# A convolution that reads one shifted buffer, its weight fold on GpSimd, and a new order of the instruction streams

## The chip, the cores and the metric

The kernel runs on the 8 cores of one Trainium2 chip. Each core works on 8 of the 64 sequences and there is no exchange between cores. The metric is the device time in microseconds of the slowest core.

## The reference

The input is 64 signals of 2 x 4096 samples. A tokenizer makes 128 tokens of 64 channels from each, and two blocks of attention and mixture of experts follow. What matters here is the beginning:

```
h = maxpool8(relu(bn1(conv1d(x,  w1 (16,2,3),  pad 1))))   # 4096 -> 512 columns, 16 channels
h = maxpool4(relu(bn2(conv1d(h,  w2 (64,16,3), pad 1))))   # 512 -> 128 columns, 64 channels
h = gamma * softmax(q.T k) v + h                           # self attention over 128 columns
h = bn3(conv1d(h, w3 (128,64,4), stride 2, pad 1))
h = h + kv_attention(layernorm(h))
h = h + ffn(layernorm(h))      # rope attention, then a router with 8 SwiGLU experts, top 2
h = h + relu_attention(layernorm(h))
h = h + moe(layernorm(h))      # a router with 8 GELU experts, top 2
```

`bn(t) = (t - m) * g / sqrt(v + eps) + b` for each channel.

## The kernel before

A core holds its 8 sequences as two streams (u = 0 and 1) of 4 sequences, each stream as two pairs (p). After the first convolution all work is written once per stream as a Python generator, for each engine. `weave` interleaves the generators: the strings in `ORDER` say, instruction group by instruction group, which stream's next step the engine is given (2 is a third generator with the preparation of weights). Each engine executes its queue in that order and waits on semaphores. `KEEP_WARM` gives for 21 places in each stream a number of filler matmuls on zeros (`keep_warm`, L660), which write to a free bank and whose results are not used. `WARM_UP` (L620) and `WARM_ON` (L633) are fillers ahead of the first and behind the first convolution.

The start goes like this. ScalarE takes the square roots of the variances (L963, L965). DVE computes the folded factors (L1124 to L1143): `w1s` and `w2s` are the weights times g / sqrt(v), `tcol[2]` the bias that is left. TensorE runs convolution 1 (L628) as 8 matmuls of 48 rows; the two halves of the signal lie in partitions 0 to 47 and 64 to 111 and take turns. DVE takes the maximum over 8 columns (L1149) into `h1raw`, 128 partitions = 4 pairs x 2 sequences x 16 channels, 512 columns.

Convolution 2 contracts 96 rows: 3 taps x 2 sequences x 16 channels. So `h1c` holds, for each of the 4 pairs g = 2u + p, three copies of that pair's 32 partitions of `h1raw`, each shifted by one column, with bias and relu applied in copying (`spread`). This makes 12 copies of 32 partitions for each half of the columns. `SPREAD` deals them out: the first halves to ScalarE (7, L973) and GpSimd (5, L489), the second halves to DVE (9, L1155) and ScalarE (3). With its copies done each pair takes one matmul, `w2s` (96 x 128) by `h1c[:, g, 1:513]` (L670). The profile shows each such fp32 matmul as two records.

Then, per stream: DVE pools by 4 (L1264), ScalarE applies bias and relu (L991), TensorE projects q, k (L677) and v (L679), scores (L688), softmax on DVE and ScalarE (L1273, L1003, L1278, L1281), transpose, values, convolution 3 (L720). On GpSimd: products for the value weights (`wvg`, L478, from the pack "tok"), the masks, products for the rotary weights (`wrot`, L498, from "att"), and the splitting of the expert weights `w13` into a high and a low part (L508, L511, from "moe0"), between the streams' own operations: L544 (the k and v deviations), L551, L556, powers with exponent -0.5 (L538, L562, L581, L591), L577 (the product with ln2).

The SyncE queue issues the transfers in the order x (four quarters), "tok", "const", "att", "moe0", "moe1"; ScalarE's queue issues "conv".

Of the kernel before, what the change touches and what calls it, by code (L numbers as in the profile page):

```python
# [27 lines left out]
U = 2  # L28
# [27 lines left out]
SPREAD = "AAPAAPAAPAPP", "VVVVVAVVAVVA"  # L56

WARM_UP, WARM_ON = 12, 5
# [7 lines left out]
    "025414235230223151321",  # L66
    "050654043334320010403",
# [4 lines left out]
    "gpsimd": "20220021112022010101122222002110212222201211011210100011100101110111100000000",  # L72
    "tensor":
        "0011000011101001001100000000011001100111111111111110000000000000111111110010100010101111001110000010"
        "0010001101111011000001111111111111010001000000010001111011100111011100111011111100111000000111111011"
        "10000011000111111011111000001100000001110111110101000000000010000111111110000010011101000000",
    "scalar":
        "0010011010100011011001000001100001101111011011100010101110110110110010100111010001111001111111000000"
        "000",
    "vector":  # L80
        "0011002100101100000010001011011101111010010100111011000110000100100111121201011001100011101010001101"
        "1111001101010111010021111110211011100112101101010000000010011010111111100101100101000010000001121101"
        "011010100101110000000",
# [64 lines left out]
def build(nc, xtaps, srcs, out):  # L148
    ctx = ExitStack()
    with ctx:  # L150
# [3 lines left out]
        def sem(name):  # L154
            return ctx.enter_context(nc.semaphore(name))
# [34 lines left out]
        neg_half = sb("neg_half", [128, HB])  # L190
        table_in = sb("table_in", [128, 1])
# [9 lines left out]
        w2s = sb("w2s", [TAPS * 2 * C1, 128])  # L201
# [3 lines left out]
        h1c = sb("h1c", [TAPS * 2 * C1, U * PR, L1 + 2])  # L205
# [14 lines left out]
        b2rest = h1c[:, 0, 0:L1]  # L220
# [106 lines left out]
        h1c_act = sem("h1c_act")  # L327
        h1c_dve = sem("h1c_dve")
        h1c_pool = sem("h1c_pool")
# [82 lines left out]
        def spread(g, tap, part):  # L412

            rows, to = slice(32 * g, 32 * g + 32), slice(32 * tap, 32 * tap + 32)
            cols = slice(part * 128, part * 128 + 128)
            return (h1c[to, g, 2 - tap:2 - tap + L1].rearrange("p (h c) -> p h c", h=2)[:, :, cols],
                    h1raw[rows, :].rearrange("p (h c) -> p h c", h=2)[:, :, cols], tcol[2][rows, 0:1])

        taken = {}
        for part in range(2):  # L420
            for k, (g, tap) in enumerate((g, tap) for g in range(U * PR) for tap in range(TAPS)):
                taken[part, g, tap] = SPREAD[part][k]

        def copies(who, part):

            return [(g, tap) for g in range(U * PR) for tap in range(TAPS) if taken[part, g, tap] == who]

        def copied(who, g):

            first = len(copies(who, 0))  # L430
            return first + len([k for k in copies(who, 1) if k[0] <= g]) if copies(who, 1) else first
# [4 lines left out]
        def _(sp):  # L436
# [6 lines left out]
            for name in ("tok", "const", "att", "moe0", "moe1"):  # L443
                load(name)
# [16 lines left out]
        def _(pool):  # L461
            def weights():
# [17 lines left out]
                pool.wait_ge(pads_ready, 1)  # L480
                pool.wait_ge(fold_ready, 2)
                pool.wait_ge(conv1_pooled, NCH // 2)
                for k, (g, tap) in enumerate(copies("P", 0)):
                    dst, src, bias = spread(g, tap, 0)
                    if k == 0:
                        pool.wait_ge(value_fold, 1)
                    else:
                        pool.wait_ge(h1c_pool, k)
                    P.tensor_scalar(dst, src, bias, 0.0, ALU.add, ALU.max).then_inc(h1c_pool, 1)  # L489
                pool.wait_ge(landed["const"], 16)  # L490
                pool.wait_ge(h1c_pool, len(copies("P", 0)))
# [124 lines left out]
        def _(pe):  # L616
# [36 lines left out]
            def stream(u):  # L653
# [302 lines left out]
        def _(act):  # L956
# [10 lines left out]
            act.wait_ge(pads_ready, 1)  # L967
            act.wait_ge(fold_ready, 2)
            for part in range(2):
# [140 lines left out]
        def _(dve):  # L1110
# [3 lines left out]
            V.memset(h1c[0:32, :, 1:2], 0.0)  # L1114
            V.memset(h1c[64:96, :, L1:L1 + 1], 0.0)
# [7 lines left out]
            for at, end in ((0, C1), (C1, C1 + C2)):  # L1123
                fold.mark(V.reciprocal(srow[:, at:end], sroot[:, at:end]))  # L1124
                fold.wait()
                fold.mark(V.tensor_tensor(srowg[:, at:end], srow[:, at:end], packs["conv"][:, 128 + at:128 + end], ALU.mult))
                fold.wait()
                if at == 0:
                    V.tensor_tensor(w1s[:, :].rearrange("p (b c) -> p b c", c=C1),
                                    W["w1t"].rearrange("p (b c) -> p b c", c=C1),  # L1130
                                    srowg[:, 0:C1].unsqueeze(1).broadcast_to([128, B, C1]), ALU.mult).then_inc(fold_ready, 1)
            V.tensor_tensor(w2s[:, :].rearrange("p (b c) -> p b c", c=C2),
                            W["w2t"][0:TAPS * 2 * C1, :].rearrange("p (b c) -> p b c", c=C2),
                            srowg[0:TAPS * 2 * C1, C1:C1 + C2].unsqueeze(1).broadcast_to([TAPS * 2 * C1, 2, C2]), ALU.mult)
            dve.wait_ge(root_ready, 2)
            V.tensor_tensor(tcol[0][:, :], W["cb"], W["cm"], ALU.subtract)
            fold.mark(V.reciprocal(scol[1][:, :], scol[0][:, :]))
            fold.wait()
            fold.mark(V.tensor_tensor(scol[2][:, :], scol[1][:, :], W["cg"], ALU.mult))
            fold.wait()  # L1140
            fold.mark(V.tensor_tensor(tcol[1][:, :], tcol[0][:, :], scol[2][:, :], ALU.mult))
            fold.wait()
            V.tensor_tensor(tcol[2][:, :], tcol[1][:, :], W["cbe"], ALU.add).then_inc(fold_ready, 1)  # L1143

# [7 lines left out]
            dve.wait_ge(fold_ready, 2)  # L1152
# [105 lines left out]
            def stream(u):  # L1258
# [39 lines left out]
                dve.wait_ge(fold_ready, 2)  # L1298
# [262 lines left out]
def lay_out(a):  # L1561
# [16 lines left out]
    p = "L0_tok_"  # L1578
    L = constants()
    w1t, w2t = zeros(128, B, C1), zeros(128, 2, C2)  # L1580
    for tap in range(TAPS):
        for b in range(B):
            for at in ((tap * B + b) * 2, 64 + (tap * B + b) * 2):
                w1t[at:at + 2, b, :] = a[p + "w1"][:, :, tap].T
        for b in range(2):
            at = (tap * 2 + b) * C1
            w2t[at:at + C1, b, :] = a[p + "w2"][:, :, tap].T
    L["w1t"], L["w2t"] = w1t.reshape(128, -1), w2t.reshape(128, -1)
    for k, n in (("g1", C1), ("g2", C2), ("v1", C1), ("v2", C2)):
        L[k] = np.broadcast_to(a[p + k][None, :], (128, n))  # L1590
    wqk, bq, bk = zeros(128, 128), zeros(128, 1), zeros(128, 1)
    for b in range(2):
        wqk[C2 * b:C2 * b + C2, 32 * b:32 * b + CQ] = a[p + "wq"].T
        wqk[C2 * b:C2 * b + C2, 64 + 32 * b:64 + 32 * b + CQ] = a[p + "wk"].T
        bq[32 * b:32 * b + CQ, 0] = a[p + "bq"]
        bk[64 + 32 * b:64 + 32 * b + CQ, 0] = a[p + "bk"]
    L.update(wqk=wqk, bq=bq, bk=bk, wv=diag2(a[p + "wv"].T), bv=col(a[p + "bv"], 2))
    L["w3"] = np.concatenate([a[p + "w3"].transpose(1, 2, 0).reshape(C2, TAPS3 * 128)] * 2, axis=0)
    L["gamma"] = np.broadcast_to(a[p + "gamma"].reshape(1, 1), (128, 1))
    for k in ("b", "g", "be", "m", "v"):  # L1600
# [64 lines left out]
```

## Time and profile before

| | |
|---|---|
| median of 3 runs | 165.39 us (164.99 to 165.6) |
| profiled execution | 165.5 us, span of the slowest core 163.7 us |
| spans of the 8 cores | 161.2 to 163.7 us |
| busy on the slowest core | TensorE 144.0 (88%), DVE 125.4 (77%), ScalarE 70.1 (43%), GpSimd 57.2 (35%) |
| granted TensorE clock, mean of each core | 0.961 to 0.979 |

Engines in the rows: PE is TensorE's matmul, PEld its weight load, DVE VectorE, ACT ScalarE, POOL GpSimd, SP SyncE. The share of busy time is a mean over the whole span; fillers count as busy.

### The profile page before, as it was taken

To read this page: it belongs to the slowest core of one execution; us is meant where nothing else is said; L and a number is where in the kernel's file an instruction comes from. 1 tells how busy PE (TensorE), PEld (TensorE's weight loads), DVE (VectorE), ACT (ScalarE), POOL (GpSimd) and SP (SyncE) were. 2 spreads that over 40 slices of the span, in tenths; PEclk is the share of its full clock that TensorE was granted. 3 is DMA by queue.
4 is the path that set the end of the run, shared out by engine and by line. 5 is a ranking of instruction groups with operands and counts; after the bars stand their busy time and mean duration, and the time that the engine had idled before them with its cause. 6 is when DMAs were issued, how large, how long until landed. Compare 5 with 4: busy or idle time off the path is not lost.

```text
span 163.7 us, 2506 instructions; the slowest of 8 cores (161.2 to 163.7 us)
## 1 busy us (share of the span) xinstructions
PE 144.0 (88%) x870; PEld 105.7 (65%) x870; DVE 125.4 (77%) x326; ACT 70.1 (43%) x152; POOL 57.2 (35%) x97
## 2 busy tenths in 40 slices
PE   7980899998547998999998999999999989899980
PEld 2320346555224774777956887789999976589970
DVE  0699246489998779868267797697999887978984
ACT  3148019652301266662536556578001132179900
POOL 3059200023428849000349900000000585411862
PEclk9996559999999999999999999999999999999999
DMA  6999700000000000000000000000000000000011
GB/s 149 202 342 343 287 32 0 4 2 0 0 0 0 4 4 0 0 0 0 4 0 0 0 2 4 0 0 0 4 0 0 0 4 0 2 0 0 4 32 32
DMA packets 2220, 5.96 MB, mean 36 GB/s; under 512 B 1248, under 2 KB 1376, under 8 KB 1952
## 3 DMA queue, kind: packets, MB, share of 16 engines
q1 hardware_dynamic: 2064, 5.59, 11.6%
q10 hardware_dynamic: 144, 0.22, 0.6%
q8 instruction: 7, 0.11, 0.3%
q14 instruction: 5, 0.04, 0.1%
HBM read 5.54 MB, written 0.26 MB: 35 GB/s over the span
## 4 chain that ended last, share of the span: by engine, by line
PE 70%; DVE 18%; POOL 5%; issue 3%; ACT 2%; POOLq 0%; DVEq 0%
PE PS L841 11%; PE PS L863 8%; PE PS L660 8%; PE PS L860 5%; PE PS L670 4%; PE PS L949 4%; POOL h1c L489 4%; PE PS L620 3%; PE PS L804 3%; PE PS L783 3%; PE PS L934 2%; PE PS L757 2%; PE PS L793 2%; PE PS L650 2%; DVE h1raw L1149 2%
## 5 line engine op out<-in xcount | busy, mean ns | idle before, releaser
L660 PE MATMUL PS<-zeros 128*128 128x512 bf16 x101 | 26.7, 379 | 0.0
L841 PE MATMUL PS<-FT,w13h 128*128 128x512 f32 x44 | 17.7, 402 | 0.0
L841 PE MATMUL PS<-FT,w13l 128*128 128x512 f32 x44 | 17.2, 392 | 0.0
L1448 DVE TENSOR_TENSOR hidden<-PS,gates 128x512 f32<-128x512 f32 x22 | 14.5, 686 | 3.5 <-ACT gates L1074 2.8
L863 PEld LDWEIGHTS PS<-pack_moe,hidden 128*128 128x128 f32 x128 | 17.0, 191 | 0.0
L863 PE MATMUL PS<-pack_moe,hidden 128*128 128x64 f32 x128 | 16.9, 265 | 0.0
L1074 ACT ACTIVATE gates<-PS 128x512 f32<-128x512 f32 x22 | 12.4, 599 | 8.2 <-PE PS L841 8.2
L591 POOL TENSOR_TENSOR rstd<-var,neg_half 128x2 f32<-128x2 f32 x4 | 2.8, 702 | 34.5 <-DVE var L1194 34.5
L660 PEld LDWEIGHTS PS<-zeros 128*128 128x128 bf16 x101 | 9.9, 102 | 6.6 <-issue 0.7
L1248 DVE TENSOR_TENSOR combined<-PS,WT 128x512 f32<-128x512 f32 x16 | 11.0, 687 | 2.4 <-PE PS L863 1.8
L670 PE MATMUL PS<-h1c,w2s 96*128 96x512 f32 x8 | 7.1, 1073 | 5.5 <-POOL h1c L489 5.5
L860 PE MATMUL PS<-pack_moe,hidden 128*128 128x192 f32 (+1 forms) x48 | 12.0, 331 | 0.0
L841 PEld LDWEIGHTS PS<-FT,w13h 128*128 128x128 f32 x44 | 8.3, 188 | 2.4 <-ACT gates L1074 0.8
L1255 DVE TENSOR_REDUCE H<-combined 128x64 f32<-128x576 f32 x8 | 9.2, 1144 | 0.2
L841 PEld LDWEIGHTS PS<-FT,w13l 128*128 128x128 f32 x44 | 8.3, 188 | 1.4
L531 POOL TENSOR_TENSOR combined<-combined 128x256 f32<-128x256 f32 (+2 forms) x12 | 6.0, 504 | 8.5 <-DVE combined L1248 7.9
L544 POOL TENSOR_TENSOR hidden<-hidden,pack_att 128x512 f32<-128x512 f32 x2 | 2.5, 1270 | 18.0 <-DVE hidden L1306 18.0
L949 PEld LDWEIGHTS PS<-pack_moe,hidden 128*128 128x128 f32 x64 | 8.5, 192 | 0.3
L949 PE MATMUL PS<-pack_moe,hidden 128*128 128x128 f32 x64 | 8.4, 275 | 0.0
L670 PEld LDWEIGHTS PS<-h1c,w2s 96*128 96x128 f32 x8 | 2.5, 330 | 9.1 <-issue 9.1
L783 PE MATMUL PS<-hidden,ublk 128*128 128x512 f32 x16 | 8.2, 592 | 0.0
L1050 ACT ACTIVATE hidden<-hidden 128x512 f32<-128x512 f32 x8 | 5.0, 630 | 7.3 <-DVE hidden L1412 7.3
(222 smaller groups left out, 341.8 us busy)
## 6 DMA issues: line engine op xcount, KB each, us to landing
pack_moe<-moe SPq DMA_DIRECT2D x1, 1952.0 KB, 16.7
pack_att<-att SPq DMA_DIRECT2D x1, 1034.5 KB, 11.4
xw<-xtaps SPq DMA_DIRECT2D x4, 192.0 KB, 4.8
pack_const<-const SPq DMA_DIRECT2D x1, 546.0 KB, 8.7
pack_moe<-moe SPq DMA_DIRECT2D x1, 512.0 KB, 16.6
pack_tok<-tok SPq DMA_DIRECT2D x1, 386.0 KB, 7.1
out<-hidden SPq DMA_DIRECT2D x4, 64.0 KB, 1.7
pack_conv<-conv ACTq DMA_DIRECT2D x1, 215.5 KB, 3.9
```

The costliest lines, as they stand in the source:

```text
L489: P.tensor_scalar(dst, src, bias, 0.0, ALU.add, ALU.max).then_inc(h1c_pool, 1)
L660: T.matmul(bank(u, n), zeros[:, 0:128], zeros[:, :], start=True, stop=True)
L670: T.matmul(bank(u, p), w2s[:, :], h1c[:, g, 1:L1 + 1], start=True, stop=True).then_inc(conv2_mm[u], 1)
L783: T.matmul(o, ublk[u][:, t // 2, t % 2, :], kblk[u][:, t // 2, :, :], start=False, stop=True)\
L841: ins = T.matmul(bank(u, k % 3), w[:, j, n, :].bitcast(F32R), FT[u][:, :, :].bitcast(F32R), start=(m == 0), stop=(m == 1))
L860: T.matmul(o[:, es[0] * C:(es[-1] + 1) * C], hh[u][:, NE + t, q * NT:(q + 1) * NT], w2r[:, t, 0:len(es) * C], start=True, stop=False)
L863: ins = T.matmul(o[:, e * C:(e + 1) * C], hh[u][:, e, q * NT:(q + 1) * NT], w2[:, e, :], start=False, stop=(e == es[-1]))
L949: ins = T.matmul(o[:, j * 128:(j + 1) * 128], gg[u][:, j, q * NT:(q + 1) * NT], gw2[:, j, :], start=False, stop=(j == NK - 1))
L1074: A.activation(sa[j % 3][u][:, :], bank(u, 2 * j % 3), ACT.Silu).then_inc(act_ready[u], 1)
L1248: V.tensor_tensor(tmp[u][:, q, 0:NE, :], o.rearrange("p (e c) -> p e c", e=NE), WT[k - 1][u][:, q, :].unsqueeze(2).broadcast_to([128, NE, ...
L1255: return V.tensor_reduce(out=dst[:, q, :], in_=tmp[u][:, q, :, :].rearrange("p e c -> p c e"), axis=AX, op=ALU.add)
L1448: V.tensor_tensor(hh[u][:, j, :], bank(u, (2 * j + 1) % 3), sa[j % 3][u][:, :], ALU.mult)\
```

## The change

- `h1c` and its 24 copies go. A single buffer `h1` of 128 partitions and 514 columns takes bias and relu of `h1raw` in two instructions: ScalarE the first half-columns (after 4 poolings), DVE the second (after 8).
- Convolution 2 becomes, per stream, 3 taps x 2 pairs: 64 rows (both streams' channels of pair p) of `h1`, shifted by the tap, accumulated over the taps in one bank per pair. The weights of a tap and stream hold zeros for the other stream's rows. 12 matmuls in place of 4.
- `w2t` grows from 128 to 768 columns (3 taps x 2 streams x 128), leaves the pack "conv" and comes as a pack "conv2" of its own (393 KB), issued after x and before "tok".
- The fold of bias and of the second weights moves from DVE to GpSimd: a power with exponent -1, four small operations, the product of 64 columns, the product of 768 columns. DVE keeps the first weights' fold and one reciprocal.
- `WARM_ON` goes from 5 to 10. `KEEP_WARM` and four of the `ORDER` strings are new; fillers in the two streams go from 51 and 50 to 49 and 57.
- `b2rest` moves from `h1c` to a free part of `xw`.

```diff
-SPREAD = "AAPAAPAAPAPP", "VVVVVAVVAVVA"
-WARM_UP, WARM_ON = 12, 5
+WARM_UP, WARM_ON = 12, 10
 KEEP_WARM = (
-    "025414235230223151321",
-    "050654043334320010403",
+    "020023436430233251510",
+    "802465143304310003433",
 )
 ORDER = {
     "sync": "1100",
-    "gpsimd": "20220021112022010101122222002110212222201211011210100011100101110111100000000",
+    "gpsimd": "22222222222001101020101011222202021121120010111210100011100101110110010001000",
     "tensor":
-        "0011000011101001001100000000011001100111111111111110000000000000111111110010100010101111001110000010"
-        "0010001101111011000001111111111111010001000000010001111011100111011100111011111100111000000111111011"
-        "10000011000111111011111000001100000001110111110101000000000010000111111110000010011101000000",
+        "0001100001111111111010000011111111111111110000100100000000000111111111111100000000001111110000000001"
+        "0001000110111011100000111111111111100000000001000001000111100011110001111100011111101110011111101110"
+        "010110000011111111011111000001101100000010111111110000000000000011010111111111100000010011100100000",
...
-    "conv": [("w1t", 128), ("g1", C1), ("g2", C2), ("v1", C1), ("v2", C2), ("w2t", 128),
+    "conv": [("w1t", 128), ("g1", C1), ("g2", C2), ("v1", C1), ("v2", C2),
              ("cb", 3), ("cg", 3), ("cbe", 3), ("cm", 3), ("cv", 3)],
+    "conv2": [("w2t", TAPS * U * 128)],
...
+        def rectified(part):
+            cols = slice(part * (L1 // 4), (part + 1) * (L1 // 4))
+            return [t.rearrange("p (h c) -> p h c", h=2)[:, :, cols] for t in (h1[:, 1:L1 + 1], h1raw[:, :])]
...
-            for name in ("tok", "const", "att", "moe0", "moe1"):
+            for name in ("conv2", "tok", "const", "att", "moe0", "moe1"):
...
+                pool.wait_ge(root_ready, 2)
+                fold.wait()
+                fold.mark(P.tensor_tensor(scol[1][:, :], scol[0][:, :], neg_one[:, :], ALU.pow))
+                fold.mark(P.tensor_tensor(tcol[0][:, :], W["cb"], W["cm"], ALU.subtract))
+                fold.wait()
+                fold.mark(P.tensor_tensor(scol[2][:, :], scol[1][:, :], W["cg"], ALU.mult))
+                fold.wait()
+                fold.mark(P.tensor_tensor(tcol[1][:, :], tcol[0][:, :], scol[2][:, :], ALU.mult))
+                fold.wait()
+                P.tensor_tensor(tcol[2][:, :], tcol[1][:, :], W["cbe"], ALU.add).then_inc(col_ready, 1)
+                pool.wait_ge(fold_ready, 2)
+                fold.mark(P.tensor_tensor(srowg[:, C1:C1 + C2], srow[:, C1:C1 + C2], packs["conv"][:, 128 + C1:128 + C1 + C2],
+                                          ALU.mult))
+                fold.wait()
+                pool.wait_ge(landed["conv2"], 16)
+                P.tensor_tensor(w2s.rearrange("p t u (b c) -> p (t u b) c", c=C2),
+                                W["w2t"].rearrange("p (n c) -> p n c", c=C2),
+                                srowg[:, C1:C1 + C2].unsqueeze(1).broadcast_to([128, TAPS * U * 2, C2]), ALU.mult)\
+                    .then_inc(w2_ready, 1)
...
-                for k, (g, tap) in enumerate(copies("P", 0)):
...
-                    P.tensor_scalar(dst, src, bias, 0.0, ALU.add, ALU.max).then_inc(h1c_pool, 1)
...
-                for p in range(PR):
-                    yield
-                    g = u * PR + p
-                    pe.wait_ge(conv1_pooled, NCH)
-                    pe.wait_ge(h1c_pool, copied("P", g))
-                    pe.wait_ge(h1c_dve, copied("V", g))
-                    pe.wait_ge(h1c_act, copied("A", g))
-                    T.matmul(bank(u, p), w2s[:, :], h1c[:, g, 1:L1 + 1], start=True, stop=True).then_inc(conv2_mm[u], 1)
+                for tap in range(TAPS):
+                    yield
+                    if tap == 0:
+                        pe.wait_ge(conv1_pooled, NCH)
+                        pe.wait_ge(pads_ready, 1)
+                        pe.wait_ge(h1_act, 1)
+                        pe.wait_ge(h1_dve, 1)
+                        pe.wait_ge(w2_ready, 1)
+                    for p in range(PR):
+                        r = slice(64 * p, 64 * p + 64)
+                        ins = T.matmul(bank(u, p), w2s[r, tap, u, :], h1[r, tap:tap + L1], start=(tap == 0),
+                                       stop=(tap == TAPS - 1))
+                        if tap == TAPS - 1:
+                            ins.then_inc(conv2_mm[u], 1)
...
-            for part in range(2):
-                act.wait_ge(conv1_pooled, (part + 1) * NCH // 2)
-                for g, tap in copies("A", part):
-                    dst, src, bias = spread(g, tap, part)
-                    A.activation(dst, src, ACT.Relu, bias=bias).then_inc(h1c_act, 1)
+            act.wait_ge(col_ready, 1)
+            act.wait_ge(conv1_pooled, NCH // 2)
+            dst, src = rectified(0)
+            A.activation(dst, src, ACT.Relu, bias=tcol[2][:, 0:1]).then_inc(h1_act, 1)
...
-            for g, tap in copies("V", 1):
-                dst, src, bias = spread(g, tap, 1)
-                V.tensor_scalar(dst, src, bias, 0.0, ALU.add, ALU.max).then_inc(h1c_dve, 1)
+            dve.wait_ge(col_ready, 1)
+            dst, src = rectified(1)
+            V.tensor_scalar(dst, src, tcol[2][:, 0:1], 0.0, ALU.add, ALU.max).then_inc(h1_dve, 1)
```

Read off the strings: TensorE now gets stream 0's three taps, two taps of stream 1, stream 0's projection, 2 fillers and scores, then stream 1's last tap, 8 fillers and its projection. GpSimd gets all its first preparations, the rotary products and the first four operations on w13 ahead of stream 0's L544, and a w13 product between stream 0's L577 and L581.

## Rows read from the trace of the kernel before

**Rows 1.** Spans and mean granted clock by core, two of the eight.

```profile
core 3: 161.2 us, clock 0.978
core 5: 163.7 us, clock 0.969
```

**Rows 2.** Timeline of PE, 0 to 37 us, slowest core: start, us, operation, idle before.

```profile
6.42 3.96 PE L628 MATMUL PS<-xw,w1s 48*128 48x512 f32 x16
10.31 1.25 PE L633 MATMUL PS<-zeros 128*128 128x512 bf16 x5
17.08 7.13 PE L670 MATMUL PS<-h1c,w2s 96*128 96x512 f32 x8 [5.51 <-POOL h1c L489]
24.03 0.61 PE L677 MATMUL PS<-hidden,pack_tok 128*128 128x256 f32 x2
```

**Rows 3.** Windows: length, busy of PE, PEld, DVE, ACT, POOL, then PEclk, DMA share, GB/s.

```profile
13.00:14.00 1.00, 0.00 (x0) 0.00 (x0) 0.94 (x3) 0.95 (x3) 0.94 (x1) 0.91 1.11 327
14.00:17.00 3.00, 0.00 (x0) 0.00 (x0) 2.53 (x7) 1.66 (x4) 2.79 (x3) 0.50 1.07 339
17.00:24.00 7.00, 6.92 (x8) 2.86 (x9) 2.08 (x3) 0.51 (x1) 0.52 (x2) 0.50 0.43 160
...
41.00:44.00 3.00, 1.39 (x9) 0.84 (x8) 2.86 (x12) 1.25 (x3) 0.96 (x2) 1.00 0.00 0
```

**Rows 4.** Timelines of DVE, ACT and POOL, 0 to 44 us, slowest core.

```profile
7.84 4.88 DVE L1149 TENSOR_REDUCE h1raw<-PS 128x64 f32<-128x512 f32 x8 [0.17 <-PE PS L628]
12.75 3.97 DVE L1155 TENSOR_SCALAR h1c<-h1raw,tcol 32x256 f32<-32x256 f32 x9
...
20.86 0.69 DVE L1264 TENSOR_REDUCE hidden<-PS 128x128 f32<-128x512 f32 x1 [1.02 <-PE PS L670]
...
35.74 1.23 DVE L1312 TENSOR_TENSOR hmd<-hmean,tmean 128x32 f32<-128x32 f32 x1
...
42.87 0.18 DVE L1312 TENSOR_TENSOR hmd<-hmean,tmean 128x32 f32<-128x32 f32 x1
...
4.96 0.28 ACT L965 ACTIVATE scol<-pack_conv,eps 128x3 f32<-128x3 f32 x1
10.45 5.28 ACT L973 ACTIVATE h1c<-h1raw,tcol 32x256 f32<-32x256 f32 x10 [5.21 <-DVE h1raw L1149]
21.59 0.51 ACT L991 ACTIVATE hidden<-hidden,tcol 128x256 f32<-128x256 f32 x1 [5.86 <-DVE hidden L1264]
...
9.71 0.19 POOL L477 TENSOR_TENSOR bvg<-pack_tok 128x1 f32<-128x1 f32 x1 [7.62 <-DMA pack_tok<-tok]
...
10.60 6.38 POOL L489 TENSOR_SCALAR h1c<-h1raw,tcol 32x256 f32<-32x256 f32 x5 [0.34 <-DVE h1raw L1149]
...
35.66 1.27 POOL L544 TENSOR_TENSOR hidden<-hidden,pack_att 128x512 f32<-128x512 f32 x1 [18.02 <-DVE hidden L1306]
```

**Rows 5.** Timeline of PE on core 3, the first projection.

```profile
22.52 0.59 PE L677 MATMUL PS<-hidden,pack_tok 128*128 128x256 f32 x2
```

**Rows 6.** Groups of POOL by form: busy us, mean ns of one, idle before.

```profile
L511 POOL TENSOR_TENSOR w13l<-pack_moe,w13h 128x512 fp32r<-128x512 f32 x5 | 6.9, 1373 | 0.2
...
L508 POOL CAST w13h<-pack_moe 128x512 fp32r<-128x512 f32 x5 | 3.6, 730 | 0.0
...
L562 POOL TENSOR_TENSOR zrstd<-zvar,neg_half 128x4 f32<-128x4 f32 x2 | 2.4, 1195 | 0.0
...
L498 POOL TENSOR_TENSOR wrot<-pack_att 128x128 f32<-128x128 f32 x4 | 1.5, 397 | 0.0
```

**Rows 7.** DMA issues: KB, us from issue to landing.

```profile
pack_moe<-moe SPq DMA_DIRECT2D x1, 1952.0 KB, 16.7
```

**Rows 8.** Timelines of POOL and DVE, 79 to 84 us, slowest core.

```profile
80.02 0.64 POOL L577 TENSOR_TENSOR gates<-x,pack_att 128x256 f32<-128x256 f32 x1 [14.69 <-DVE x L1425]
80.92 1.02 POOL L581 TENSOR_TENSOR rms<-ms,neg_half 128x4 f32<-128x4 f32 x1 [0.27 <-DVE ms L1429]
...
82.77 0.70 DVE L1432 TENSOR_TENSOR gates<-gates,rms 128x256 f32<-128x256 f32 x1
```

More of the change, by code:

```diff
@@ L190, in build @@
         neg_half = sb("neg_half", [128, HB])
+        neg_one = sb("neg_one", [128, 3])
         table_in = sb("table_in", [128, 1])
@@ L204, in build @@
         h1raw = sb("h1raw", [128, L1])
-        h1c = sb("h1c", [TAPS * 2 * C1, U * PR, L1 + 2])
+        h1 = sb("h1", [128, L1 + 2])
         w13h = sb("w13h", [128, NJ * 2 * 128])
@@ L217, in build @@
         wvo = sb("wvo", [128, 128])
-        b2rest = h1c[:, 0, 0:L1]
+        b2rest = xw[0:3 * BLOCK, 0:NE * C]
         hidden = sbs("hidden", [128, NJ * TOK])
@@ L326, in build @@
         conv1_pooled = sem("conv1_pooled")
-        h1c_act = sem("h1c_act")
-        h1c_dve = sem("h1c_dve")
-        h1c_pool = sem("h1c_pool")
+        h1_act = sem("h1_act")
+        h1_dve = sem("h1_dve")
+        pool_fold = sem("pool_fold")
+        col_ready = sem("col_ready")
+        w2_ready = sem("w2_ready")
         value_fold = sem("value_fold")
@@ L410, in column @@
             return n // 2 + NCH // 2 * (n % 2)
[L412 to L419, printed above, removed]
-        for part in range(2):
[L421 to L431, printed above, removed]
+        def rectified(part):
+            cols = slice(part * (L1 // 4), (part + 1) * (L1 // 4))
+            return [t.rearrange("p (h c) -> p h c", h=2)[:, :, cols] for t in (h1[:, 1:L1 + 1], h1raw[:, :])]
         block = ctx.enter_context(nc.Block())
@@ L466, in weights @@
                 P.memset(neg_half[:, :], -0.5)
+                fold = Chain(pool, pool_fold)
+                fold.mark(P.memset(neg_one[:, :], -1.0))
                 for u in range(U):
@@ L478, in weights @@
                 P.tensor_tensor(wvg[:, :], W["wv"], W["gamma"].broadcast_to([128, 128]), ALU.mult).then_inc(value_fold, 1)
-                pool.wait_ge(pads_ready, 1)
-                pool.wait_ge(fold_ready, 2)
-                pool.wait_ge(conv1_pooled, NCH // 2)
-                for k, (g, tap) in enumerate(copies("P", 0)):
[L484 to L488, printed above, removed]
-                    P.tensor_scalar(dst, src, bias, 0.0, ALU.add, ALU.max).then_inc(h1c_pool, 1)
                 pool.wait_ge(landed["const"], 16)
-                pool.wait_ge(h1c_pool, len(copies("P", 0)))
                 P.tensor_copy(causal_b[:, :], W["causal"])
@@ L1122, in _ @@
             fold.n = 1
[L1123 to L1137, printed above, removed]
+            fold.mark(V.reciprocal(srow[:, 0:C1], sroot[:, 0:C1]))
             fold.wait()
-            fold.mark(V.tensor_tensor(scol[2][:, :], scol[1][:, :], W["cg"], ALU.mult))
+            fold.mark(V.tensor_tensor(srowg[:, 0:C1], srow[:, 0:C1], packs["conv"][:, 128:128 + C1], ALU.mult))
             fold.wait()
-            fold.mark(V.tensor_tensor(tcol[1][:, :], tcol[0][:, :], scol[2][:, :], ALU.mult))
-            fold.wait()
-            V.tensor_tensor(tcol[2][:, :], tcol[1][:, :], W["cbe"], ALU.add).then_inc(fold_ready, 1)
+            V.tensor_tensor(w1s[:, :].rearrange("p (b c) -> p b c", c=C1), W["w1t"].rearrange("p (b c) -> p b c", c=C1),
+                            srowg[:, 0:C1].unsqueeze(1).broadcast_to([128, B, C1]), ALU.mult).then_inc(fold_ready, 1)
+            V.reciprocal(srow[:, C1:C1 + C2], sroot[:, C1:C1 + C2]).then_inc(fold_ready, 1)
             for n in range(NCH):
@@ L1576, in col @@
         return np.tile(v, n)[:, None]
-    p = "L0_tok_"
+    p_ = "L0_tok_"
     L = constants()
-    w1t, w2t = zeros(128, B, C1), zeros(128, 2, C2)
+    w1t, w2t = zeros(128, B, C1), zeros(2, U, 2, C1, TAPS, U, 2, C2)
     for tap in range(TAPS):
         for b in range(B):
+            u, p, n = b // HB, b // 2 % PR, b % 2
             for at in ((tap * B + b) * 2, 64 + (tap * B + b) * 2):
[L1584 to L1587, printed above, removed]
+                w1t[at:at + 2, 2 * (p * U + u) + n, :] = a[p_ + "w1"][:, :, tap].T
+        for u in range(U):
+            for b in range(2):
+                w2t[:, u, b, :, tap, u, b, :] = a[p_ + "w2"][:, :, tap].T
@@ L1596, in lay_out @@
[L1596 to L1599, printed above, removed]
+        wqk[C2 * b:C2 * b + C2, 32 * b:32 * b + CQ] = a[p_ + "wq"].T
+        wqk[C2 * b:C2 * b + C2, 64 + 32 * b:64 + 32 * b + CQ] = a[p_ + "wk"].T
+        bq[32 * b:32 * b + CQ, 0] = a[p_ + "bq"]
@@ L1600, in lay_out @@
+        bk[64 + 32 * b:64 + 32 * b + CQ, 0] = a[p_ + "bk"]
+    L.update(wqk=wqk, bq=bq, bk=bk, wv=diag2(a[p_ + "wv"].T), bv=col(a[p_ + "bv"], 2))
+    L["w3"] = np.concatenate([a[p_ + "w3"].transpose(1, 2, 0).reshape(C2, TAPS3 * 128)] * 2, axis=0)
+    L["gamma"] = np.broadcast_to(a[p_ + "gamma"].reshape(1, 1), (128, 1))
     for k in ("b", "g", "be", "m", "v"):
-        L["c" + k] = np.concatenate([col(a[f"{p}{k}1"], B), col(a[f"{p}{k}2"], 2), col(a[f"{p}{k}3"], 1)], axis=1)
+        L["c" + k] = np.concatenate([col(a[f"{p_}{k}1"], B), col(a[f"{p_}{k}2"], 2), col(a[f"{p_}{k}3"], 1)], axis=1)
```

24 lines of the change are left out of this document (8 added, 16 removed).

## The prediction

> **What bounds the kernel now.** I read the cores first. Their spans go from 161.2 to 163.7 us [rows 1]; the profiled execution lasted 165.5 us, so 1.8 us lie around the slowest span, and 165.5 is 0.1 over the median of the runs shown, 165.39. Then I read TensorE in order of time on that core [rows 2]. The reader is to see one hole: the five fillers of L633 start at 10.31 and end at 11.56, the second convolution (L670) starts at 17.08, and it takes 7.13 us for 8 records. The windows say why it is slow: the granted clock is 0.91 in 13:14 and 0.50, the 1.2 GHz level, from 14 to 24 [rows 3]. TensorE had done nothing since 11.56 when the clock fell, and it had worked for about 7 us when the clock came back. The hole ends on GpSimd: its five copies of L489 fill 10.60 to 16.98, while DVE's nine (L1155) end at 16.72 and ScalarE's ten at 15.7 [rows 4]. So the path of the first 24 us is: pooling of convolution 1 (L1149, until 12.72), copies, convolution 2 at half clock, then the first projection (L677) at 24.03.
>
> Does time won there reach the end? The cores answer. On core 3 the clock returned earlier and L677 starts at 22.52 [rows 5]; its span is 161.2, so 138.7 us follow. The six cores not shown give 138.6 to 138.7 as well, though their L677 starts at 22.6 to 24.2. Core 5 has 163.7 - 24.03 = 139.7. So what comes before L677 is passed on one to one, and core 5 loses 1.0 us more behind it.
>
> **The change, part by part.**
>
> *The copies.* 24 copies go (5 GpSimd, 9 DVE, 10 ScalarE). Two remain: ScalarE rectifies the first half-columns once four poolings are done, at about 10.45 for 0.5 us, under the last poolings. DVE does the second half right behind pooling: its copies of as many columns follow each other at 3.97 / 9 = 0.44 us [rows 4]. That these now span 128 partitions instead of 32 should not matter; a bound upward is 1.2 us, GpSimd's price for such a copy. DVE is done at 12.75 + 0.44 = 13.2 and convolution 2 can start at 13.25, 3.8 us sooner. The ten fillers of WARM_ON: five took 1.25, so ten 2.5 at most; they end near 12.8 and TensorE idles some 0.5 us. In 41:44 it was busy for only 1.39 of 3 us and the clock stayed at 1.00 [rows 3], so I take 2.4 GHz.
>
> *The matmuls.* Before, 4 matmuls make 8 records. Now 12 make 24, of 64 rows, alternating between partitions 0 to 63 and 64 to 127 and between two banks. Serially that would cost 24 x 0.446 (half of L670's 7.13 / 8) = 10.7 us. The nearest row is convolution 1, which alternates between the same two halves of the array in the same way: 16 records of 512 columns in 3.96 us, 0.248 each [rows 2]. I take 0.248, for the tile shape and the pattern are the same; 0.446 stays the upper bound. Stream 0 needs 12 records, 2.97 us, to 16.2. Then DVE pools twice, 0.69 + 0.61, and ScalarE rectifies in 0.51 [rows 4]: L677 may start at 18.2. Meanwhile TensorE does two taps of stream 1, 8 x 0.248 = 2.0 us, also to 18.2. So L677 moves from 24.03 to 18.2: **-5.8 us**. The last tap of stream 1 comes behind the scores of stream 0, at about 20.4, and its projection, behind eight fillers, near 23.4; that is off the path, since stream 0's values come later still.
>
> *The fold on GpSimd.* It waits for the second root (ScalarE ends it at 5.24), then a power of 1.2 at most (L562, [rows 6]), four small operations near 0.2 to 0.3 each and a product of 64 columns: about 7.9. The weights of convolution 2 now come in their own transfer, 393 KB at the place in SP's queue where the 386 KB of "tok" stood, which landed at 9.7 (L477). The product of 768 columns: 128 columns cost 0.40 and 512 cost 1.27, so 2.27 ns a column and 1.85 us; by L511, which ran beside busy DVE phases, 2.1 [rows 6]. It ends at 11.6 to 11.8, 1.4 us ahead of need, hidden under the pooling. Cost nothing; without the cover each us costs one. DVE sheds seven small operations and a 64-column one ahead of pooling, yet its first L1149 waits for TensorE, so that gains nothing, perhaps 0.1 from the smaller first pack.
>
> *The queue of transfers.* All behind "conv2" land later by (393 - 64) KB at some 330 GB/s, 1.0 us. "tok" then lands at 10.8 and is first wanted at 18. "att" is first needed once GpSimd and stream 0 are past the softmax, well after 20. moe0 landed at 4.0 + 16.7 = 20.7 or a bit later [rows 7] and will be there by about 22.
>
> *GpSimd's order.* Four rotary products, the value product and the first four operations on w13 now stand ahead of stream 0's L544. After moe0 lands at 22 these four take 2 x 0.73 + 2 x 1.37 = 4.2 us [rows 6], to 26.1; L544 is wanted at 35.66 - 5.8 = 29.9, so nothing queued behind them waits. What they do is collide. While L544 ran from 35.66 to 36.93, DVE's L1312 on 32 columns lasted 1.23 us [rows 4]; its twin of the other stream, at 42.87, took 0.18. DVE's normalisation of stream 0's softmax falls at about 23, into the w13 operations: from 0 to 1.37 later, and I take 0.4, as it meets one of them somewhere in the middle. **+0.4**. On the other side the rotary products leave the stage from 35 to 52, where DVE is busy nearly throughout and two such collisions were seen: 0 to 1.0, I take **-0.5**. The Trainium skill, "SBUF — State Buffer", section "SBUF: two separate sides", says that the port pair shared by DVE and GpSimd is an exclusive lock held for a whole instruction. The L1312 row agrees; by the rule at its worst the softmax step would lose the whole 1.37, and the sum would be 1.0 worse.
>
> *The redrawn order later on.* Between stream 0's ln2 product (L577) and its root (L581) stands now a w13 product of 1.27 to 1.37. Before, L577 started at 80.02 and L581 at 80.92, and DVE used the result at 82.77 [rows 8]. Now L581 ends at about 83.1 on the old scale, and DVE's own next operation meets another w13 cast (0.73): 0.3 to 1.0, I take **+0.5**. Fillers: 106 instead of 101. By the strings, the part before the experts has as many as before within a few, and the last stage (behind the down projections) has 26 instead of 21. A filler in front of a wait is free; if none were, 5 x 0.25 = 1.2. I take **+0.5**. The other swaps in the four strings I cannot price apart: 0, within 1 us either way.
>
> Sum: -5.8 + 0.4 - 0.5 + 0.5 + 0.5 = **-4.9**. Span 163.7 - 4.9 = 158.8, plus 1.8 is 160.6 against this execution, 160.5 against the median. Cross-check: a core like core 3 would end at 18.2 + 138.7 + 0.9 = 157.8, so core 5 with its own 1.0 stays the slowest, or the spread between cores shrinks, as the clock's part of it goes.
>
> **Rivals.**
>
> A. *The gain comes but part is given back* later: the two streams are now nearer or farther apart than the order was drawn for, or collisions take the full bounds (1.4 instead of 0.4, 1.0 and 1.2 instead of 0.5 each, 0 instead of -0.5): +2.7, so 163.2. For it: core 5 already loses 1.0 us that the others do not. Against: seven cores pass on differences of 1.6 us without loss.
>
> B. *The 64-row matmuls gain no overlap, or the clock falls anyway.* Serial at full clock: stream 0 ends at 18.6, stream 1's two taps (8 records) at 22.2; L677 at 22.2 is -1.8, with the other terms +0.9 the time is 164.5. At 1.2 GHz with overlap, 20 records x 0.5 = 9.9 give 23.2, about 165.4. Against: the 0.248 of convolution 1 [rows 2] and an idle time of only some 0.5 us.
>
> C. *More is won:* no collision at 23, the full 1.0 back in the DVE stage, fillers free: 165.4 - 5.8 - 1.0 + 0.3 = 158.9 or somewhat less.
>
> D. *Slower:* the product of 768 columns waits for its transfer. Each us past 13.2 costs one. The clock fell some 2.3 us after TensorE's last filler before; now that would be at 15. From a start at 15.0 convolution 2 runs 7 us (14 records) at half clock, then 6 x 0.248: L677 at 23.5, -0.5, and with +0.9 of the other terms slower by 0.4: 165.8; a start at 16.5 gives 167.3. It decides from 15.0 on, which needs the transfer to land at 13, 3.3 us later than "tok" did. On the eight cores L477 began between 9.19 and 9.80, so this is unlikely.
>
> **Chances.** A measurement of this kernel tells 0.5%, 0.8 us, from no change. Forecast (159 to 161.8) 0.62; A (161.8 to 164.5) 0.19; B 0.07; C (under 159) 0.06; D and orders that hurt more than they save, slower, 0.06. B lies half under and half within 0.5%. Faster 0.90, same 0.04, slower 0.06. The range for 8 in 10 goes from 158.7 to 163.4: it holds the forecast, most of A and half of C.
>
> **What would show it.** Right: L670's successor starts at 13.2 to 13.5, 24 records in about 6 us with clock 1.00 from 13 to 25; L677 near 18.2; GpSimd's 768-column product ends before 12.7; 138.7 to 140 us from L677 to the end. Wrong: a clock of 0.5 after 13; records at 0.45; a transfer named as what the product waited for beyond 11; a softmax step or L581 that waits over 1.4 us; more than 141 us behind L677.

## The result and the profile after

| | before | changed |
|---|---|---|
| median of 4 runs | 165.47 us (164.99 to 165.6) | 159.35 us (158.91 to 159.45) |
| profiled execution, slowest span | 165.5, 163.7 us (core 5) | 159.45, 157.7 us (core 3) |
| granted clock, mean of each core | 0.961 to 0.979 | 0.992 to 0.999 |

The ratio is 0.963, with a 95% interval of 0.9603 to 0.9657. Against 165.47 the kernel gained 6.1 us; the forecast was 4.9 less, and 160.5 in 158.7 to 163.4.

The spans by core, all eight, and TensorE in order of time on the slowest one; they answer to [rows 1] and [rows 2].

```profile
core 0: 156.5 us, clock 0.998
core 1: 157.4 us, clock 0.997
core 2: 156.7 us, clock 0.999
core 3: 157.7 us, clock 0.994
core 4: 157.4 us, clock 0.995
core 5: 156.6 us, clock 0.992
core 6: 157.6 us, clock 0.994
core 7: 155.9 us, clock 0.997
```

```profile
7.22 3.70 PE L624 MATMUL PS<-xw,w1s 48*128 48x512 f32 x16 [1.16 <-DVE w1s L1125]
10.86 2.33 PE L629 MATMUL PS<-zeros 128*128 128x512 bf16 x10
13.90 4.56 PE L669 MATMUL PS<-h,xw 64*128 64x512 f32 x20 [0.71 <-DVE h L1137]
18.63 0.70 PE L679 MATMUL PS<-hidden,pack_tok 128*128 128x256 f32 x2 [0.17 <-ACT hidden L990]
```

The hole of 5.51 us in front of convolution 2 has shrunk to 0.71, and its end is named as DVE's one instruction, no longer GpSimd's copies. The 20 records ahead of the first projection take 4.56 us, 0.228 each. The projection, L677 before and L679 now, begins at 18.63. The windows of the same core answer to [rows 3]: the clock does not move.

```profile
14.00:17.00 3.00, 3.00 (x15) 1.55 (x17) 0.25 (x1) 0.00 (x0) 0.80 (x3) 1.00 1.03 333
17.00:24.00 7.00, 6.75 (x37) 3.15 (x34) 4.21 (x8) 4.63 (x13) 2.54 (x5) 1.00 0.63 220
```

On DVE, ScalarE and GpSimd of the same core, in the timelines that answer to [rows 4]:

```profile
8.38 4.88 DVE L1132 TENSOR_REDUCE h1raw<-PS 128x64 f32<-128x512 f32 x8 [0.75 <-PE PS L624]
13.29 0.35 DVE L1137 TENSOR_SCALAR h<-h1raw,tcol 128x256 f32<-128x256 f32 x1
...
23.48 1.31 DVE L1263 TENSOR_TENSOR hidden<-hidden,rinv 128x512 f32<-128x512 f32 x1
...
30.77 1.23 DVE L1294 TENSOR_TENSOR hmd<-hmean,tmean 128x32 f32<-128x32 f32 x1
...
37.36 1.23 DVE L1294 TENSOR_TENSOR hmd<-hmean,tmean 128x32 f32<-128x32 f32 x1
...
5.98 0.36 ACT L965 ACTIVATE sroot<-pack_conv,eps 128x80 f32<-128x80 f32 x1 [3.31 <-DMA pack_conv<-conv]
...
9.47 1.80 POOL L480 TENSOR_TENSOR xw<-pack_conv,srowg 128x768 f32<-128x768 f32 x1 [0.72 <-DMA pack_conv<-conv]
```

The reader is to see four things. The copy of 128 partitions and 256 columns took 0.35 us. The product of 768 columns ended at 11.27, 2.4 us before DVE's copy was done (1.3 to 3.0 before convolution 2 on the eight cores). The softmax step L1263 took 1.31 us where the same operation takes 0.69 elsewhere; on the eight cores it took 0.69 to 1.65. And L1294, which was L1312, is now slow for both streams, where before only the first was [rows 4]. ScalarE's first root, the landing of the first pack, has become what sets the start: it began between 4.23 and 5.98 on the eight cores, and L679 followed it by 12.65 to 13.14 us.

### The profile page after: what moved, and what is told of

Same layout as the page of the kernel before. It is cut to its first block, busy times and chain, and to the rows that moved or that the text cites. A ratio compares the mean times of both kernels' runs of the same rounds, so it can differ in the third digit from the quotient of the medians.

```text
span 157.7 us, 2530 instructions; the slowest of 8 cores (155.9 to 157.7 us)
## 1 busy us (share of the span) xinstructions
PE 144.4 (92%) x896; PEld 106.0 (67%) x896; DVE 116.7 (74%) x310; ACT 62.9 (40%) x141; POOL 54.1 (34%) x100
## 3 DMA queue, kind: packets, MB, share of 16 engines
q1 hardware_dynamic: 2208, 5.98, 12.9%
## 4 chain that ended last, share of the span: by engine, by line
PE 69%; DVE 20%; DMA 3%; ACT 3%; issue 3%; DVEq 0%
PE PS L843 13%; PE PS L865 8%; PE PS L656 8%; PE PS L862 5%; PE PS L806 4%; PE PS L951 4%; DMA pack_conv<-conv 3%; PE PS L785 3%; DVE h1raw L1132 3%; PE PS L936 3%; PE PS L669 3%; PE PS L646 2%; PE PS L759 2%; PE PS L795 2%; DVE hidden L1246 2%
## 5 line engine op out<-in xcount | busy, mean ns | idle before, releaser
L656 PE MATMUL PS<-zeros 128*128 128x512 bf16 x106 | 28.5, 379 | 0.0
L1390 DVE TENSOR_REDUCE nmx<-PS 128x4 f32<-128x512 f32 x8 | 5.5, 689 | 5.0 <-PE PS L785 5.0
L806 PEld LDWEIGHTS PS<-va,hidden 128*128 128x128 f32 x64 | 7.8, 192 | 0.5 <-issue 0.5
L806 PE MATMUL PS<-va,hidden 128*128 128x17 f32 x64 | 7.7, 254 | 0.0
```

Source lines behind the costliest of these rows:

```text
L656: T.matmul(bank(u, n), zeros[:, 0:128], zeros[:, :], start=True, stop=True)
L806: ins = T.matmul(bank(u, 0)[:, at:at + VW], pT[s % 2][u][:, h, :], va[u][:, s, h // (NH // NKV), :], start=True, stop=True)
```

## The experiments

All times are medians; the changed kernel, run again beside the second group, gave 159.28 us, and the kernel before between 165.6 and 166.0 in the three groups. "Rest" is a core's span less the start of its first projection; in the kernel before it is 138.6 to 138.7 us on seven cores and 139.7 on core 5, in the changed kernel 138.9 to 139.1 on six and 139.3 and 139.4 on cores 6 and 1.

**The clock by itself.** The kernel before with more fillers.

```diff
-WARM_UP, WARM_ON = 12, 5
+WARM_UP, WARM_ON = 12, 30
```

> The kernel before with 30 fillers behind convolution 1 instead of 5, so that TensorE has work until about 16.9; the copies stay. Theory, the hole costs twice, by the wait and by the clock that it takes down: the clock stays at 2.4 GHz, the 8 records take 3.6 us instead of 5.5 to 7.1, L677 comes at about 20.8 to 21.3, the time is 161.8 to 162.5 us, so the clock alone is worth 3 us on the slowest core and the removed copies the other 3. Rival, the clock falls in spite of the fillers or costs little: 164.5 to 165.5 us.

Measured: 162.62 us, ratio 0.9818 (0.9778 to 0.9858). TensorE on the slowest core:

```profile
10.93 6.65 PE L633 MATMUL PS<-zeros 128*128 128x512 bf16 x29
17.66 3.68 PE L670 MATMUL PS<-h1c,w2s 96*128 96x512 f32 x8
21.18 0.60 PE L677 MATMUL PS<-hidden,pack_tok 128*128 128x256 f32 x2
```

The same 8 records that took 7.13 us [rows 2] take 3.68. So about 3 of the 6 us could be had without touching the copies: they were the clock's price, and a line of fillers saves them. The changed kernel is another 3.3 us faster. The time is 0.1 above the forecast, and the slowest core here, core 2, has the rest of 139.6 that only core 5 had before; so has core 1.

**The clock from the other side.** The changed kernel without its ten fillers.

```diff
-WARM_UP, WARM_ON = 12, 10
+WARM_UP, WARM_ON = 12, 0
```

> The changed kernel without the ten fillers behind convolution 1: TensorE is idle from about 10.9 to 13.9, some 3 us. Theory, the fillers are needed to keep the clock: in the kernel before it fell about 2.3 us after the last filler on the slowest core, so here it falls on some cores during convolution 2, whose 20 records then take up to 9 us instead of 4.6; slowest core 161 to 164 us. Rival, the idle time is too short to cost the clock: 159.4 within 0.5.

Measured: 161.61 us, 0.9758 (0.9711 to 0.9805), 2.3 more than the changed kernel. TensorE idles for 2.8 to 3.0 us on all cores. On cores 0 and 3 the 20 records still took 4.56 us; on five others 6.26. The length of the pause does not tell them apart: core 0 kept the clock through 2.95 us without work, core 5 lost it with 2.77. The slowest core, 6, in timeline and windows:

```profile
13.36 7.51 PE L669 MATMUL PS<-h,xw 64*128 64x512 f32 x20 [2.97 <-DVE h L1137]
```

```profile
12.00:13.00 1.00, 0.00 (x0) 0.00 (x0) 0.96 (x3) 0.00 (x0) 0.00 (x0) 0.76 1.05 314
13.00:19.00 6.00, 5.64 (x14) 2.73 (x16) 0.25 (x2) 0.00 (x0) 2.22 (x7) 0.50 1.00 324
19.00:20.00 1.00, 1.00 (x6) 0.36 (x4) 1.00 (x2) 0.00 (x0) 0.00 (x0) 0.83 0.87 342
```

The metric takes the slowest core, so it pays for the unluckiest of eight.

**A late transfer (rival D).** The pack of the second weights goes behind "att".

```diff
-            for name in ("conv2", "tok", "const", "att", "moe0", "moe1"):
+            for name in ("tok", "const", "att", "conv2", "moe0", "moe1"):
```

> The changed kernel with the pack of the second weights issued behind 'att' instead of ahead of 'tok'. It lands at about 16, the 768-column product ends at about 18, and convolution 2 starts there instead of at 13 to 13.9. Rival D of the prediction: TensorE is idle from 13.2 on, the granted clock falls to 1.2 GHz, the first 7 us of convolution 2 run at half pace, L677 comes at about 26.4, the time is 167 to 168 us, slower than before. Rival, the clock holds: only the 4.4 us of the later start are lost, 163.5 to 164 us.

Measured: 167.36 us, 1.0103 (1.0059 to 1.0147), slower than before by 1%. The slowest core, 7, in timeline and windows:

```profile
20.07 6.85 PE L669 MATMUL PS<-h,xw 64*128 64x512 f32 x20 [7.35 <-POOL xw L480]
27.11 0.70 PE L679 MATMUL PS<-hidden,pack_tok 128*128 128x256 f32 x2 [0.19 <-ACT hidden L990]
```

```profile
13.00:20.00 7.00, 0.00 (x0) 0.00 (x0) 0.03 (x1) 0.00 (x0) 1.88 (x2) 0.85 1.01 339
20.00:24.00 4.00, 3.93 (x10) 2.00 (x12) 0.00 (x0) 0.00 (x0) 3.55 (x11) 0.50 0.41 153
25.00:27.00 2.00, 1.92 (x10) 0.61 (x6) 1.29 (x2) 0.45 (x1) 1.70 (x2) 1.00 0.00 0
```

The time lies in the forecast range, but by two misses that cancel: convolution 2 started at 18.2 to 20.1 and not at 18, and its 20 records took 6.0 to 7.6 us and not 8.4, as the clock was back after some 4.6 us on this core. The rest is 138.8 to 139.0 us on every core, so the loss stayed wholly in front of the projection. Rival D's mechanism is real in both its parts, the wait and the clock; it did not occur in the change because the transfer is issued early.

**What makes the 64-row matmuls cheap.** Two runs. In the first each pair's three taps follow each other:

```diff
-                    for p in range(PR):
-                        r = slice(64 * p, 64 * p + 64)
-                        ins = T.matmul(bank(u, p), w2s[r, tap, u, :], h1[r, tap:tap + L1], ...)
+                    for k in (2 * tap, 2 * tap + 1):
+                        p, t = k // TAPS, k % TAPS
+                        r = slice(64 * p, 64 * p + 64)
+                        ins = T.matmul(bank(u, p), w2s[r, t, u, :], h1[r, t:t + L1], ...)
```

> The changed kernel, the same 12 matmuls of convolution 2, but a pair's three taps one after the other (p 0: taps 0, 1, 2, then p 1), so that consecutive matmuls mostly use the same half of the array. Theory, the alternation between the halves lets them overlap: the records go from 0.23 to between 0.35 and 0.45 us, 20 records ahead of L677 cost 2.4 to 4 us more, 162 to 163.5 us. Rival, the halves are served in turn anyway or the pooling sets the pace: within 0.5 us of the changed kernel's 159.4.

Measured: 160.98 us (160.13 to 161.75), and 20 records in 5.38 us on all cores, 0.82 more than in the changed kernel. The last tap of stream 1 takes 1.98 us instead of 1.13, and the rest is 139.3 to 139.6. Neither the 2.4 to 4 us of the theory nor nothing. The four executions fall in two pairs, near 160.2 and near 161.7. In the profiled one of the longer pair ScalarE's first root on core 5 began at 6.08, the granted clock was 0.50 from 8 to 11 and convolution 1 took 5.40 us instead of 3.70; the run of the fold below has the same on its core 5, so it is no matter of the order of the taps, and about 0.8 us of this median comes with it.

In the second, all matmuls are on one half, and pair 1's own channels are left out:

```diff
-                        r = slice(64 * p, 64 * p + 64)
+                        r = slice(0, 64)
```

> The changed kernel with every matmul of convolution 2 on partitions 0 to 63, both pairs; pair 1's own channels are left out, so that no matmul uses the other half of the array and none can overlap with another. The prediction's own theory, the low price comes from alternating halves: 0.44 to 0.46 us a record, 20 records 9 us instead of 4.6, time near 164. Rival, after the in-turn run (0.27 a record): a 64-row record of 512 columns takes 0.22 to 0.27 in whatever half, half of a 96-row record's 0.46; 20 records 5.3 to 5.5 us, time 160 to 160.5, and the alternation only hides the weight loads.

Measured: 163.71 us, 0.988 (0.9828 to 0.9933).

```profile
13.58 8.82 PE L669 MATMUL PS<-h,xw 64*128 64x512 f32 x20 [0.72 <-DVE h L1137]
22.33 0.70 PE L679 MATMUL PS<-hidden,pack_tok 128*128 128x256 f32 x2
```

That is 0.441 a record, nearly a 96-row record's 0.46 in the run with 30 fillers. The rival, that a 64-row record is cheap of itself, has fallen; the prediction's theory of overlap stands. The two banks still take turns in this run, so it is the halves and not the banks that give the overlap. It also fits the first run: with taps in turn 12 of the 20 records lie on one half and 12 x 0.441 = 5.3 us, measured 5.38; alternating, 10 lie on each and 10 x 0.441 = 4.4, measured 4.56. In the trace of the run with the taps in turn the first two records start alone, then come eight pairs, 0.43 us apart and the two of a pair within 0.11 us of each other, then two alone. The records that release the poolings are the 9th, 14th and 20th to start, just where this puts the last ones of each set of taps. The halves thus progress side by side even when the program gives six records for one and then six for the other.

**The redrawn order.** The changed kernel with the strings and filler counts of before.

```diff
-    "tensor": "0001100001111111111010...",   # and the other ORDER strings, KEEP_WARM
+    "tensor": "000111000011101001001...",    # those of before, three taps per stream fitted in
```

> The changed kernel with the four ORDER strings and the filler counts of the kernel before; only the first steps of TensorE are fitted to three taps per stream (000111). Theory, the gain is made before the first projection (L677) and the redrawn order adds little: stream 1's third tap now stands ahead of L677, 4 more records x 0.23 us, so L677 comes 0.9 us later than in the changed kernel and the time is 160 to 161 us. Rival, the redrawn order carries a good part of the gain: 162 us or more, lost behind L677.

Measured: 160.4 us (159.87 to 161.07). From the start of convolution 2 to the projection 5.35 us instead of 4.73, as four more records stand ahead; that is 0.6 us. The rest is 139.2 to 139.3 on seven cores and 138.7 on one, against 138.9 to 139.1 on six cores of the changed kernel: 0.3 us more on most. (The one fast core is the one where DVE's L1304 took 0.17 us instead of 0.66.) So the new order is worth 0.6 us before the projection and some 0.3 behind it, together near the 1.05 between the medians.

**The fold.** Column operations and the product of 64 columns back on DVE.

```diff
-            V.reciprocal(srow[:, C1:C1 + C2], sroot[:, C1:C1 + C2]).then_inc(fold_ready, 1)
+            fold.mark(V.reciprocal(srow[:, C1:C1 + C2], sroot[:, C1:C1 + C2]))
+            ...   # srowg, tcol[0], scol[1], scol[2], tcol[1], tcol[2] as in the kernel before
```

> The changed kernel with the column operations and the product of 64 columns back on DVE ahead of pooling; GpSimd keeps the product of 768 columns. The prediction's theory, DVE waits for TensorE there anyway: within 0.2 us of the changed kernel. Rival, from the cores: pooling began 2.89 us after the first square root in the kernel before on most cores and begins 2.40 after it now, so the first L1149 comes 0.4 to 0.6 us later and the time is 159.8 to 160.

Measured: 159.42 us (159.16 to 160.63) beside 159.28 of the changed kernel in the group before: no difference that can be told. On most cores pooling began 2.57 us after the first root here, 2.40 in the changed kernel and 2.89 in the kernel before. On those cores of this run it began right behind DVE's last column operation, and not behind a wait for TensorE as the prediction had it for all cores. So the part is worth 0.17 us there. The remaining 0.32 is about the product of the second weights (L1132 of the kernel before, 0.29 us), which DVE has lost in both. The forecast of the time held, its reason only in part; the rival took the difference of two kernels for that of this part alone.

**The collision behind convolution 3.** The product L540 goes from GpSimd to DVE, first in the changed kernel, then in the kernel before.

```diff
-                P.tensor_tensor(hdkv[u][:, :, :, :], ...)      # GpSimd, 1.27 us
...
+                dve.wait_ge(hdev_ready[u], 1)
+                V.tensor_tensor(hdkv[u][:, :, :, :], ...)      # DVE, ahead of L1294
```

> The changed kernel with the product of the k and v deviations (L540, 1.27 us on GpSimd) done by DVE (0.69) right ahead of L1294. Theory, DVE's 32-column L1294 lasts 1.23 instead of 0.18 us because GpSimd's L540 holds it: here it is 0.18, DVE has 0.69 more and 1.05 less work for each stream, 0.3 to 0.8 us less between convolution 3 and the first rope norm, 158.6 to 159.1. Rival, L1294 is slow of itself or the gain is eaten by GpSimd's next operation: 159.4 to 160.5.

Measured: 158.03 us (157.85 to 159.74), 0.9567 (0.9524 to 0.961), 1.25 less than the changed kernel, more than the 0.3 to 0.8 of the theory. DVE on the slowest core:

```profile
30.70 0.68 DVE L1288 TENSOR_TENSOR hidden<-hidden,pack_att 128x512 f32<-128x512 f32 x1
31.30 0.18 DVE L1294 TENSOR_TENSOR hmd<-hmean,tmean 128x32 f32<-128x32 f32 x1
...
37.38 0.18 DVE L1294 TENSOR_TENSOR hmd<-hmean,tmean 128x32 f32<-128x32 f32 x1
```

The rest falls to 137.75 to 137.94 us on all cores, 1.1 less. The two L1294 give back 1.05 us each; the two products cost DVE's sequence only some 0.5 each and not 0.69. On the slowest cores, from stream 1's softmax step (L1263, at 28.68 in the changed kernel, 28.74 in this one) to stream 0's L1294 it was 2.09 us and is 2.56 with the product; from one L1294 to the next it was 6.59 with 1.05 of waiting in it and is 6.08. Giving the fuller engine two more products of 0.69 us shortens the kernel.

> The kernel before, with the product of the k and v deviations done by DVE instead of GpSimd, nothing else. Theory, the stage behind convolution 3 lost time to GpSimd's hold on DVE in both kernels, 1.0 us more on core 5: what follows L677 takes 137.6 to 138.2 us on every core instead of 138.7 on some and 139.7 on others, 164 to 164.6. Rival, DVE is the fuller engine there and the additional 0.69 a stream makes it longer: 165.5 to 166.5.

Measured: 164.7 us, 0.9928 (0.9899 to 0.9958), 0.9 less than the kernel before; the rest 138.3 to 138.5 on every core, not the 137.6 to 138.2 forecast. Against the seven ordinary cores that is a gain of 0.3 only: L1312 of stream 0 falls from 1.23 to 0.18 us, but that of stream 1 rises from 0.18 to 0.72. The 1.0 us by which core 5 alone was slower is found on no core of this run. In the kernel before it sat here, in DVE's timeline on core 5 (first two rows) and on core 3 (last two):

```profile
43.09 0.72 DVE L1316 SCALAR_TENSOR_TENSOR hmd<-hmd 128x32 f32<-128x32 f32 x1
...
44.06 1.30 DVE L1322 TENSOR_SCALAR hvar<-hmss 128x4 f32<-128x4 f32 x1
```

```profile
41.56 0.72 DVE L1316 SCALAR_TENSOR_TENSOR hmd<-hmd 128x32 f32<-128x32 f32 x1
...
42.53 0.17 DVE L1322 TENSOR_SCALAR hvar<-hmss 128x4 f32<-128x4 f32 x1
```

An operation on 4 columns took 1.30 us or 0.17, and GpSimd's L544 began within 0.01 us of it on both cores, at 44.07 and 42.54. The run with 30 fillers bears this out: L1322 took 1.30 us on its cores 1 and 2, the two with a rest of 139.6, and 0.17 on the six others, again with L544 0.01 us or less behind it on all eight. So the 1.0 us belongs to no core; it fell on three of 16. That the two engines race for something there, decided by less than the records resolve, is the reading that fits; what decides it is not shown.

**The landing of the first pack.**

```diff
-    "conv": [("w1t", 128), ("g1", C1), ("g2", C2), ("v1", C1), ("v2", C2),
-             ("cb", 3), ...],
+    "conv": [("w1t", 128), ("g1", C1), ("v1", C1), ("cb", 3), ...],
+    "norm2": [("g2", C2), ("v2", C2)],    # second on ScalarE's queue
```

> The changed kernel with the first pack cut in two: w1t, the first norm's rows and the columns (175 columns, 90 KB) come first, the rows of the second norm in a transfer of their own behind it on the same queue. Theory, the landing of that pack (4.2 to 6.0 us by core) sets the whole start, and less of it lands sooner: square roots, w1s, pooling, L677 all 0.2 to 0.6 us earlier, 158.8 to 159.2. Rival, the landing depends on how the transfers of x share the engines and not on the size: within 0.3 of the changed kernel; or the second square root and the product of 64 columns come late and hold the weights of convolution 2.

Measured: 158.79 us (158.64 to 159.29), 0.9601 (0.9569 to 0.9632), 0.5 below the changed kernel, but the intervals overlap. The roots did begin sooner, between 4.27 and 5.07 us instead of 4.23 to 5.98, but not all of it reached pooling, which began up to 3.2 us behind the root instead of 2.4. On core 7, the slowest, the first weights were ready at 5.74 and convolution 1 began only at 6.42, behind the 12 fillers of the warm-up, which took 5.30 us there against 4.05 on core 3. On that core the warm-up and no longer the pack held convolution 1.

> The changed kernel with the first pack cut in two and the k and v deviations' product on DVE together. Theory, the two gains lie in different stages and add: 0.4 of the first, 1.1 to 1.2 of the second, 157.5 to 157.9 us. Rival, the first has no gain of its own (its interval met the changed kernel's): 158.0 to 158.3.

Measured: 158.03 us (157.81 to 158.16), 0.9541 (0.9504 to 0.9579), no different from the moved product alone and in the rival's range. Whether the cut has a gain of its own stays open. The two kernels with the moved product, at 158.03, beat both kernels of the case.

## Why the prediction was right, and where it was off

- *The copies and the hole.* Right, with its mechanism: start of convolution 2 at 13.25 forecast for core 5, 13.00 measured there, with DVE's copy at 0.35 us for 0.44. The slowest core now is another, with 13.90, because its first root, behind the landing of the first pack, began only at 5.98.
- *The clock.* Right: 1.00 throughout. The runs with 30 and with 0 fillers show that it was worth about 3 us before and that the ten fillers are needed now.
- *0.248 a record.* Measured 0.228. The bound of 0.446 for serial matmuls is 0.441 in the run on one half. The overlap was taken from convolution 1 and is the right cause.
- *L677 at 18.2, -5.8.* On core 5 at 17.73, -6.3. From slowest core to slowest, 24.03 to 18.63, -5.4. The forecast did not reckon with the spread of the landings of the first pack.
- *The fold and its transfer at no cost.* Right for GpSimd: 1.80 us for 1.85, done at 11.27. That DVE gains nothing by shedding its part was read off core 5, where pooling waited for TensorE; on six other cores of the kernel before it began 2.89 us behind the root, now 2.40 at best.
- *The softmax collision, +0.4.* It occurred as described, by chance of the core: L1263 lost 0.62 us on core 3, 0.96 on core 1 and nothing on three cores. On core 3 convolution 3 moved by -3.64 where the projection had moved by -3.89, +0.25; but on core 5, where L1263 lost nothing, it was +0.13, so about half of that has another cause. Most of a loss of 0.6 is absorbed; the two cores that lost the most, 1 and 6, are the two whose rest is 139.4 and 139.3.
- *The stage behind convolution 3, -0.5.* This step failed in sign. I saw that the rotary products would leave, not that L544 of stream 1 would then start at once and hit L1312 of that stream too. On core 3 the first norm behind the stage (L1381, now L1363) moved by -3.23, so +0.4. On core 5 the same stage gave back the 1.0 us of L1322. The prediction counted that 1.0 as core 5's own and carried it along; the run with 30 fillers has it on two other cores.
- *L581 behind a w13 product, +0.5.* It did come 1.07 us later behind L577 (1.97 us instead of 0.90), but DVE was busy with the other stream's normalisation until 76.75, and the root ended at 76.74: cost 0.
- *Fillers, +0.5.* From DVE's use of that root to the end core 3 lost and won nothing (-3.45 there, -3.5 at the end): cost 0 in that part.

Behind the projection I had +0.9 on top of core 5's 139.7. It was +0.4 on core 3 (138.7 to 139.1) and -0.8 on core 5 (139.7 to 138.9). The 1.2 us between forecast and result against the median are the mis-sized terms behind the projection and the vanished 1.0, less 0.4 for the late pack. So the step that failed is the stage behind convolution 3, with the 1.0 us taken for core 5's own, and the two terms of 0.5 that cost nothing; the late pack hid 0.4 of these errors in the total. Rival A's collisions occurred, but small; B and D did not. C's time, 158.9, is near the result, and two of its three conditions were met, though one by luck: fillers were free behind the root and core 5's 1.0 came back, but the softmax step did collide on five of eight cores.

The Trainium skill, "SBUF — State Buffer", section "SBUF: two separate sides", calls the port pair of DVE and GpSimd an exclusive lock for a whole instruction. The moved product bears it out: L1294 goes from 1.23 to 0.18 us as soon as L540 is not there.

## What to carry to other kernels

Where an idle stretch of TensorE ends in slow matmuls, price the clock apart from the wait: fillers alone gave back half of this gain. Compare the cores: if the time behind some point is the same on all of them, what is won before it reaches the end, and a core that differs has a collision to be found. A small operation of DVE that takes as long as GpSimd's neighbour is likely to be waiting for it, and moving that neighbour to DVE can pay though DVE is the fuller engine.

## What the runs showed of the hardware

- Matmuls of 64 rows on the two halves of the array ran side by side: 0.228 us a record, 0.441 with all on one half, 0.46 for 96 rows. Order mattered less than balance: 20 records took 5.38 us with taps in turn, 12 of them on one half, and 4.56 alternating.
- After 2.8 to 3.0 us without work two of eight cores kept the full clock through convolution 2 and six did not (20 records in 4.56, 6.26 or 7.51 us), in the same execution.
- A DVE operation on 4 columns took 0.17 us on 13 and 1.30 on 3 of 16 cores (the kernel before, with 5 and with 30 fillers), while GpSimd's product began 0.01 us or less behind it on all of them.
